# Sequence chain in three token groups of 8, 4 and 4 tiles, two among the frame steps and one among the expert blocks

## What was changed

The loop shrinks from 17 to 10 rounds of 8 steps, so 91 steps are unrolled. The tokens run in three groups of 8, 4 and 4 tiles. A group's whole chain, from the last layer to the router's gates, is cut into units, one for each frame step: the first group starts at unrolled step 8, the second at step 50. The third group's 37 units are placed among the 88 expert blocks, nine blocks for five units. The matmuls that nothing reads are gone. Attention takes two of the former batches at a time, in two units. GpSimd folds the 75 weighted vertices to 38 after its weighting, and VectorE sums 38. The gated expert outputs are summed by halves on GpSimd; before, VectorE reduced them. The low parts of the expert weights are made in eight pieces beside frame steps. The expert blocks are unrolled.

```diff
 REST = NSTEP - LOOP * STEPS
...
+GROUPS = ((0, 8), (8, 4), (12, 4))
...
+BASES = (8, 50)
+PIECES = 4
+CHUNKS = TILES // CHUNK
+MOE_BLOCKS = CHUNKS * NHB
...
+def attend_end(g):
+    return 22 + 2 * pairs_of(g)
+def route_at(g):
+    return attend_end(g) + 4 + 2 * len(token_blocks(g))
...
+def tail_units(k):
+    return [u for u in range(route_at(NG - 1) + 5) if TAIL_BASE + u * 9 // 5 == k]
...
                     pe.wait_ge(g_ready, 2 * (at + s + 1))
                     if not steps or s + 1 < steps:
                         mix((s + 1) % 2)
+                    if s % STEPS == 0 and not (steps and s + STEPS > steps):
+                        if steps:
+                            bank7_read(s)
+                        gx_sums(i + s // STEPS + 1)
                     pe.wait_ge(h2_ready, at + s + 1)
                     layer1(s % 2)
-                    if s % STEPS == 0 and not (steps and s + STEPS > steps):
-                        pe.wait_ge(gx_part2, i + s // STEPS + 1)
-                        if s == 3 * STEPS:
-                            pe.wait_ge(h_new_ready, 1)
-                        gx_sums(i + s // STEPS + 1)
...
-                        beside(s)
-            def half(d):
-                return slice(HC * d, HC * (d + 1))
...
-                return slice(HC * d + p * P, HC * d + (p + 1) * P)
...
+                            unit(g, s - base)
...
+            def scores(g, i):
+                n = batches_before(g) + i
+                pe.wait_ge(kb_ready, 2 * (g + 1))
+                pe.wait_ge(v_ready, 2 * (g + 1))
+                if i:
+                    pe.wait_ge(pt_ready, n)
+                for e in range(2):
...
+            def unit(g, u):
+                end = attend_end(g)
+                if u == 0:
+                    if g == 0:
+                        pe.wait_ge(tail_loaded, 16)
+                        pe.wait_ge(w2_ready, 1)
+                        gx_out(g, u)
+                    last_layer(g)
+                if u == 2:
+                    turn_norm(0, g)
+                if u == 3:
+                    mixer_xc(g)
+                if u == 4:
+                    mixer_z(g)
+                if u == 5:
+                    turn_xc(g)
+                if u == 6:
+                    gx_out(g, u)
...
+                if u == 7:
+                    mixer_out(g)
+                if u == 10:
+                    turn_norm(1, g)
+                if u == 11:
+                    gx_out(g, u)
+                    fc1(g, 0)
+                    fc1(g, 1)
+                if u == 12:
+                    fc1(g, 2)
+                    fc1(g, 3)
+                if u == 13:
+                    gx_out(g, u)
+                    fc2(g)
+                if u == 16:
+                    turn_norm(2, g)
+                if u == 17:
+                    gx_out(g, u)
+                    queries(g, 0)
+                    keys(g, 0)
+                if u == 18:
+                    gx_out(g, u)
+                    queries(g, 1)
+                    keys(g, 1)
+                if u == 19:
+                    gx_out(g, u)
+                    fold_keys(g, 0)
+                    fold_keys(g, 1)
+                if u == 21:
+                    make_values(g)
+                if 22 <= u <= end:
+                    i, later = divmod(u - 22, 2)
+                    if later:
+                        turn_probs(g, i)
+                    elif u < end:
+                        scores(g, i)
+                    if i and not later:
+                        gx_out(g, u)
+                        values(g, i - 1)
+                if u == end + 1:
+                    turn_y(g)
+                if u == end + 2:
+                    project_y(g)
+                for n, block in enumerate(token_blocks(g)):
+                    if u == end + 4 + 2 * n:
+                        turn_tokens(g, block)
+                if u == route_at(g):
+                    router(g)
...
+            def up(k):
+                c, b = divmod(k, NHB)
                 rows = block_of_hidden(b)[0]
+                if b == 0:
+                    pe.wait_ge(f_ready, c * CHUNK // GT + 1)
...
-                        up(i * 2 * NHB + ahead, ahead, slice(at, at + CT) if last else bass.ds(at, CT))
-                    down(i * 2 * NHB + step, step, i)
-                    if first:
-                        beside_experts(step)
-            two_chunks(0, False, True)
...
+            done = 0
+            for j in range(MOE_BLOCKS + LAG):
+                if j < MOE_BLOCKS:
+                    up(j)
+                while done < MOE_BLOCKS and done + down_lag(done) <= j:
+                    down(done)
+                    for u in tail_units(done):
+                        unit(NG - 1, u)
+                    done += 1
...
+            def tile(i, steps, rest):
                 for s in range(steps):
                     k = i * STEPS + s
                     pool.wait_ge(h2_ready, k + 2)
@@ -1052,34 +1033,64 @@
                     pool.tensor_tensor(split(h2w[:, s % 2, :], SF), split(h2[:, s % 2, :], SF),
                                        mean_a[:].rearrange("p (a v) -> p a v", a=1).to_broadcast([P, SF, V]),
                                        ALU.mult).then_inc(h2_free, 1)
+                    pool.wait_ge(h2_free, k + 3)
+                    by_frame = split(h2w[:, s % 2, :], SF)
+                    pool.tensor_tensor(by_frame[:, :, 0:PAIRED], by_frame[:, :, 0:PAIRED], by_frame[:, :, V - PAIRED:V],
+                                       ALU.add).then_inc(h2w_paired, 1)
+                    if rest:
+                        beside(s)
+            def weights_low(n):
...
+                pool.wait_ge(wh_ready, n // 2 + 1)
+                pool.tensor_tensor(lo[:, piece], m(name)[:, piece], hi[:, piece].bitcast(F32),
+                                   ALU.subtract).then_inc(wl_ready, 1)
...
+            def beside(s):
+                if 3 <= s < 3 + 2 * PIECES:
+                    weights_low(s - 3)
+                for g, base in enumerate(BASES):
+                    if s == base + attend_end(g) + 3:
...
-            spread = vb.rearrange("p (n e v) -> p n e v", e=2, v=VW)
-            pool.wait_ge(h_summed, 2)
...
+            def expert_sum(c):
+                two = slice(CHUNK * c, CHUNK * (c + 1))
+                pool.wait_ge(eo_gated, CHUNK * (c + 1))
+                if c * CHUNK == GROUPS[0][0]:
+                    pool.wait_ge(resid_ready, 2)
+                n = NE * C // 2
+                while n >= C:
+                    link(pool.tensor_tensor(eo[:, :, 0:n], eo[:, :, 0:n], eo[:, :, n:2 * n], ALU.add))
+                    n //= 2
+                pool.tensor_tensor(y_tok[:, two, :], eo[:, :, 0:C], h_tok[:, two, :], ALU.add).then_inc(out_ready, 1)
...
+            def vertex_sum(k, par, col, last):
+                if last:
+                    dve.wait_ge(h2_free, k + 3)
+                else:
+                    dve.wait_ge(h2w_paired, k + 1)
+                by_frame = split(h2w[:, par, :], SF)
+                dve.tensor_reduce(sums[:, col], by_frame if last else by_frame[:, :, 0:V - PAIRED], AX.X,
+                                  ALU.add).then_inc(h2w_free, 1)
             for k in range(4):
                 h1_relu(k, k % 2)
...
+            def unit(g, u):
+                end, route = attend_end(g), route_at(g)
+                if u == 0:
+                    h_tokens(g)
+                    measure(g, 1e-5, 1e-5)
+                if u == 1:
+                    h_residual(g)
+                    normalise(g, 2)
+                if u == 3:
+                    layer_norm_x(g)
+                if u == 4:
+                    convolve(g)
+                if u == 5:
+                    skip(g)
+                if u == 6:
+                    gate_y(g)
+                if u == 7:
+                    add_mixer(g)
+                    measure(g, 1e-5)
+                if u == 9:
+                    normalise(g)
+                if u == 10:
+                    add_x(g)
+                if u == 13:
+                    add_mlp(g)
+                    measure(g, 1e-5, 1e-6)
+                if u == 15:
+                    normalise(g, 2)
+                    layer_norm_x(g)
+                if u in (17, 18):
+                    rotate(g, u - 17, False)
+                    rotate(g, u - 17, True)
+                if 22 <= u < end and u % 2 == 0:
+                    shift(g, (u - 22) // 2)
+                if u == (22 + end) // 2:
+                    divide(g, 0)
+                if u == end:
+                    divide(g, 1)
+                if u == end + 2:
+                    add_attention(g)
+                if u == end + 3:
+                    scale_twice(g)
+                for n, block in enumerate(token_blocks(g)):
+                    if u == end + 5 + 2 * n:
+                        tokens_low(block)
+                if u == route:
+                    router_logits(g)
```

(197 more changed lines are left out.)

1126 lines of the change are left out of this document (377 added, 749 removed).

## The computation

```python
x = layer(x, A, W0, ..., relu=True)      # (32, 64, 75, 3) -> 128 channels
x = layer(x, A, W1, ..., relu=True)      # 128 channels
h = layer(x, A, W2, ..., relu=False).mean(axis=2)        # (32, 64, 64)

def mixer_and_mlp(x):
    n = layernorm(x)
    xc, z = split(n @ in_proj.T)
    xc = silu(conv1d(xc) + conv_b); z = silu(z)
    y = cumsum(xc, axis=1) * sum(ssm_B * ssm_C) + xc * ssm_D
    x = x + (y * z) @ out_proj.T
    return x + gelu(layernorm(x) @ fc1.T + fc1_b) @ fc2.T + fc2_b

def attention_and_experts(x):
    q, k, v = rope(rms(x) @ wq.T), rope(rms(x) @ wk.T), rms(x) @ wv.T
    x = x + (softmax(causal(q @ k.T / sqrt(16))) @ v) @ wo.T
    f = rms(x)
    g = normalised_top2(softmax(f @ router.T))
    return x + sum(g[e] * ((silu(f @ w1[e].T) * (f @ w3[e].T)) @ w2[e].T) for e in range(8))

h = h + mixer_and_mlp(layernorm(h))
return h + attention_and_experts(layernorm(h))
```

## Where the time went without the edit

| | before |
|---|---|
| time, median of 3 runs | 925.79 us (924.95 to 926.86) |
| profiled execution, time / span | 925.78 us / 923.9 us |
| mean granted TensorE clock | 0.964 of full speed |
| TensorE busy | 860.0 us, 93% |
| VectorE busy | 672.1 us, 73% |
| ScalarE busy | 576.5 us, 62% |
| GpSimd busy | 350.4 us, 38% |
| GpSimd weighting, line 1052, 128 x 900 | 170 times, 1,952 ns each |
| VectorE sum over vertices, line 1189, 128 x 900 | 171 times, 1,080 ns each |
| chain that ended last | TensorE 78%, VectorE 12%, ScalarE 4% |

### Profiler output for the unedited kernel

The page is one execution under the profiler, slowest core; times in us unless marked ns, Lnnn a source line. Parts: engine busy times, 40 slices in busy tenths (PEclk is TensorE's granted clock), DMA queues, the critical chain, the costliest instruction groups (busy, mean ns, idle before and its releaser), DMA issues.

```text
span 923.9 us, 18107 instructions
## 1 busy us (share of the span) xinstructions
PE 860.0 (93%) x6596; PEld 788.3 (85%) x6596; DVE 672.1 (73%) x1112; ACT 576.5 (62%) x940; POOL 350.4 (38%) x184
## 2 busy tenths in 40 slices
PE   5999999999999999999999999998999678689997
PEld 3899999999999999999999998898877355378996
DVE  4677777777777777777777777768485655667776
ACT  2566666666666666666666667787776444644332
POOL 2355555555555555555555554444344300000000
PEclk8999999999999999999999999999999779769999
DMA  4200100000000000000010000000000000000000
GB/s 146 84 8 21 21 13 7 21 21 12 9 21 21 13 7 21 21 13 7 21 21 11 9 21 19 12 14 15 7 12 1 1 1 1 1 1 1 7 6 12
DMA packets 25179, 15.72 MB, mean 17 GB/s; under 512 B 22210, under 2 KB 23860, under 8 KB 24890
## 3 DMA queue, kind: packets, MB, share of 16 engines
q1 hardware_dynamic: 25146, 15.29, 6.6%
HBM read 11.91 MB, written 3.38 MB: 17 GB/s over the span
## 4 chain that ended last, share of the span: by engine, by line
PE 78%; DVE 12%; ACT 4%; issue 3%; DMA 1%; DVEq 0%; POOL 0%; SPq 0%; ACTq 0%
PE ps L359 37%; PE ps L348 8%; PE ps L368 7%; PE ps L369 7%; PE ps L370 7%; PE ps L725 2%; PE ps L713 1%; DVE buf_r L1171 1%; DVE buf L1451 1%; DVE n_tok L1561 1%; PE ps L576 1%; PE ps L714 1%; PE ps L340 1%; DVE buf L1189 1%; PE ps L486 1%
## 5 line engine op out<-in xcount | busy, mean ns | idle before, releaser
L1052 POOL TENSOR_TENSOR buf<-buf,mean_a 128x900 f32<-128x900 f32 x170 | 331.8, 1952 | 377.5 <-ACT buf L802 370.0
L359 PE MATMUL ps<-gcn_sb,buf 113*128 113x150 f32 x2736 | 391.0, 295 | 7.6 <-DVE buf_r L1171 6.8
L359 PEld LDWEIGHTS ps<-gcn_sb,buf 113*128 113x128 f32 x2736 | 361.0, 190 | 9.6 <-DVE buf_r L1171 7.9
L1171 DVE TENSOR_TENSOR buf_r<-ps,buf_r 128x450 fp32r<-128x450 f32 x342 | 212.9, 626 | 94.6 <-ACT buf_r L786 94.4
L802 ACT ACTIVATE buf<-ps,c,bn_t 128x900 f32<-128x900 f32 x171 | 188.4, 1102 | 108.5 <-PE ps L370 108.2
L786 ACT ACTIVATE buf_r<-ps 128x450 fp32r<-128x450 f32 x342 | 187.0, 548 | 94.9 <-PE ps L359 94.7
L1189 DVE TENSOR_REDUCE buf<-buf 128x900 f32 (+1 forms) x171 | 184.7, 1080 | 2.5 <-POOL buf L1052 2.2
L1176 DVE TENSOR_SCALAR buf<-ps 113x512 f32<-113x512 f32 x140 | 96.6, 690 | 74.5 <-PE ps L348 74.5
L368 PE MATMUL ps<-buf_r,w1g_h 128*128 128x450 f32 x342 | 143.5, 420 | 1.3 <-ACT buf L802 1.3
L369 PE MATMUL ps<-buf_r,w1g_h 128*128 128x450 f32 x342 | 125.6, 367 | 0.0
L370 PE MATMUL ps<-buf_r,w1g_l 128*128 128x450 f32 x342 | 124.9, 365 | 0.0
(11 more groups left out here) (188 smaller groups left out, 628.1 us busy)
## 6 DMA issues: line engine op xcount, KB each, us to landing
gx_rows<-gx_parts SPq DMA_DIRECT2D x22, 126.6 KB, 3.7
buf_g<-gx_rows SPq DMA_DIRECT2D x43, 63.3 KB
moe_sb<-moe SPq DMA_DIRECT2D x1, 2064.0 KB, 10.6
x_tile<-x SPq DMA_DIRECT2D x22, 84.4 KB, 3.5
buf_g<-gx_rows SPq DMA_DIRECT2D x43, 42.2 KB
tail_sb<-tail SPq DMA_DIRECT2D x1, 1269.5 KB, 6.2
buf_g<-gx_rows SPq DMA_DIRECT2D x43, 21.1 KB
gcn_sb<-gcn SPq DMA_DIRECT2D x1, 586.0 KB, 4.2
```

Source lines behind the costliest of these rows:

```text
L359: mm = pe.matmul(g_ps[:, v, at:at + 2 * V], h1[:, par, b, :], g("mix", BR)[:, b % 2 * 2 * V:(b % 2 + 1) * 2 * V], start=(k == 0), stop=(k ...
L1052: pool.tensor_tensor(split(h2w[:, s % 2, :], SF), split(h2[:, s % 2, :], SF), mean_a[:].rearrange("p (a v) -> p a v", a=1).to_broadcast([P ...
L1171: dve.tensor_tensor(gl[:, par, cols], g_ps[:, v, :], gh[:, par, cols].bitcast(F32), ALU.subtract).then_inc(g_ready, 1)
```

## Measured

New time over old: 1.0299, so slower.

The change makes the kernel slower: 953.67 us (median of 4 runs, 952.93 to 954.37) against 925.63 us, a ratio of 1.0299 (95% interval 1.0284 to 1.0315). The profiled execution took 952.93 us, its span is 950.9 us, 27.0 more than before.

What follows compares the result with a forecast made beforehand. The prediction took TensorE to bound the frame steps at 3.75 us each. Frame part to 780 us, eight expert chunks 87, third group 21 of matmuls and 15 of waits, last sum and store 3: 906 us, range 886 to 930.

Steps and rivals of the forecast that it cites:

- an exposed stage: Between the last frame sum and the experts: about 104 us, half empty, which the change removes as a stage.
- the frame steps: Frame part with the first two groups' chains: ends at 720 us, plus 17, plus 47, less some 4: 780.
- the third group among the experts: Last four tiles' chain beside the expert blocks: adds about 21 us of matmuls and 15 of waits.
- the experts themselves: Expert blocks at 10.87 us a chunk: eight chunks are 87 us, and the last sum and store add 3.
- The way to slower: TensorE takes its list in order: 115 new units waiting 0.8 us each add some 40 us, giving 945.
- The chance of 0.19: Chance given to the changed kernel being slower, beside 0.75 for faster and 0.06 for within 0.2%.
- The small bet that the fold fits into a step: GpSimd's fold, 1.0 to 1.6 us behind a weighting of 1.95, fits into a 3.75 us step, barely.

## Looking back

### Why the prediction was wrong

The forecast was 906 us, faster; the kernel took 953.67, 28.0 us slower than before and 48 above the forecast. The mechanism was seen rightly: an exposed stage of 102 us between the frame steps and the experts goes away. What failed are three terms of the sum, all too small: the frame steps by 21 us, the third group among the experts by 15.6 and the experts themselves by 8.3, which make up the 44.9 us between the forecast and the span. Two causes in them had been put at nothing: the table loads, and the relu that went back to VectorE.

**The main cause of the measured outcome is two costs of about 13 us each that the change brings into the stages that remain, on top of a rearrangement that without them gained nothing.** First, the third group's gelu, exponentials and square roots alternate with the experts' silu on ScalarE: 18 table loads of 1,283 ns, 23.1 us, where the blocks need that engine. With functions that need no other table the kernel took 940.4 us, 13.3 less. Second, the unrolled frame steps keep half of the layer 0 relu on VectorE, 0.69 us a step, behind the lumps of the chain (the runs of VectorE operations that its units bring); the kernel before had it on ScalarE in all its unrolled steps but the first few, and the description of the change does not mention it. With the relu on ScalarE again the kernel took 940.8 us, 12.9 less, in runs 9.5 us apart. With both taken away (and GpSimd's fold undone, which alone moved the time by 1.4 us, within the noise) it took 930.5: 23.1 of the 28.0 us are gone, and it is still 4.7 above before. That kernel has other functions than the reference in its last four tiles; it prices the loads and cannot be used as it is.

**The third group: 36 us forecast, 47.3 measured with the group left out, 51.6 by the length of the expert stage.** The forecast had 21 us of matmuls and 15 of waits, and named gelu, exp and silu on ScalarE as a reason for the waits, but did not count the loads. The profile of before showed loads of 1.28 us each, 21 in all. They account for the miss: without them the group costs 34.0 us by the times and 36.7 by the stage, which is the forecast. Part of the price came by way of the clock: the granted clock was 0.89 in the expert stretch and 0.95 with one table, and TensorE's busy time fell by 8.6 us while its idle time fell by 5.4.

**The experts without any group: 90 us forecast, 98.3 measured.** The forecast took the steady pace of 10.87 us a chunk and 3 us for the end. The pace was right: with the third group left out, 161 matmuls ran in 20 us from 826 us on, which is 10.9 us for the 88 of a chunk. But the first 18 us have 104, at a clock of 0.81, where that pace gives 145: 5 us. The rest lies mostly at the end, whose parts no run separates; in the changed kernel, from the last gating to the last addition, GpSimd works 3.1 us in a row.

**The frame steps: to 780 us forecast, 801 measured.** The forecast scaled the first half's price by tiles: 12 tiles for 8, so half as much again. The second group, 4 tiles, was worth 33 us in that sum; leaving it out showed 38.9. By the starts of the changed kernel's frame steps, the 21 steps of mixer, MLP and projections cost some 39 us above the plain pace with 8 tiles and 31 with 4; the attention that follows went more nearly by tiles, 26 and 13. The same number of units stands in line, each with its wait, whatever its width; that this is the reason is argued and not shown. The larger part of the miss is waits for VectorE: TensorE was idle 48.7 us in these steps, for 10.7 before; 32.3 of them were for VectorE's relu and low parts. With the relu on ScalarE it was idle 40.6 us, and the steps were 10.7 us shorter. A few of the 21 us stay open, as the frame steps of two kernels with the same code there ended 6.6 us apart.

**The way to slower was named, with 945 us**: in-order waits of 0.8 us for each of 115 units, with lumps of VectorE work. The waits behind those lumps came, but that way had neither the table loads nor the moved relu in it, so that it came within 9 us is in part luck. The chance of 0.19 was too small, and the range of 886 to 930 us was laid around a sum whose waits were taken from a kernel with the relu on ScalarE. The small bet that the fold fits into a step held: 1.95 and 0.98 us, and the loop at its old pace.

That the exposed stage was worth so little to remove can be seen in its rows: TensorE was busy there for 75.2 of 102 us, 15 of that with matmuls that nothing reads:

```profile
L576 PE MATMUL ps<-w_h,w1g_h 128*128 128x512 f32 x52 | 15.0, 449 | 0.0
```

What could be won was its idle time and these, some 42 us (and what a clock above its 0.80 gives to the matmuls that stay), and here the chain brought waits of its own to the stages it moved into: TensorE's idle time from 338 us to the end rose from 51.5 us to 79.4, while its busy time stayed the same, 534.4 and 533.5. With both costs gone and the fold undone the frame steps were 79 us longer than before and the experts 28, against 102 saved, and TensorE was still idle for 65.7 us, 40.7 of them in the frame steps. Which of the remaining waits could be removed no run shows.

### What to carry to other kernels

When a chain is woven into another stage, count for each engine what the neighbours make it change: a unit on ScalarE with another function costs two table loads, here 2.57 us beside 0.84 us of work. Price the units by their number as well as by their width: by the step times, a group half as wide kept four fifths of the price in the first part of the chain, though the whole group cost 38.9 us for some 65. Removing a stage whose work stays can win little more than its idle time and its useless work, here some 42 us; look where the waits go. An unrolled or changed version of a loop should also be compared line by line with the old one for which engine has which operation; here one eviction had quietly gone back to the busier engine.

### What the runs showed of the hardware

Some of VectorE's operations on SBUF stand still while a GpSimd operation runs. Two stretches of the changed kernel's timeline, VectorE and then GpSimd:

```profile
593.89 0.23 DVE L1420 TENSOR_TENSOR moe_sb<-moe_sb,tail_sb 128x64 f32<-128x64 f32 x1
594.16 0.22 DVE L1421 TENSOR_REDUCE r_c<-moe_sb 128x8 f32<-128x64 f32 x1
594.41 1.95 DVE L1422 TENSOR_TENSOR moe_sb<-tail_sb,r_c 128x64 f32<-128x64 f32 x1
596.39 1.02 DVE L1427 SCALAR_TENSOR_TENSOR moe_sb<-moe_sb 128x64 f32<-128x64 f32 x1
```

```profile
594.33 1.95 POOL L1033 TENSOR_TENSOR buf<-buf,mean_a 128x900 f32<-128x900 f32 x1 [0.55 <-ACT buf L810]
596.36 0.98 POOL L1038 TENSOR_TENSOR buf<-buf 128x444 f32<-128x444 f32 x1
```

The operation of line 1422, 0.23 us at its shortest, took 1.95 and ended 0.08 us after GpSimd's. In the unrolled frame steps 39 operations were lengthened by 32.0 us in sum, each with a GpSimd operation that ended inside it; before, from 560 to 718 us, 4 by 4.9 us. Not touched were the low parts, which have an operand in PSUM (0.61 to 0.63 us in each of 342, before and after), and the sums over the vertices (0.61 to 0.63 us in the unrolled steps).

The Trainium skill, page "SBUF — State Buffer", section "Who interferes with whom", says the same: an instruction of VectorE with two inputs in SBUF contends with one of GpSimd that reads SBUF, and the pair of ports that they share is "an exclusive lock". The trace agrees, with 1.95 us for 0.23. As a forecast of the time it would have misled here: with the fold undone, and the lengthening down to 20.7 us, the kernel was no faster.

A table load took 1.28 us each time. The Trainium skill, page "ScalarE activation tables: per-element evaluation and per-set limits", section "What a function is on this engine", gives 1283 ns for two functions in different sets and none within one; the trace has that figure for all 18 loads among the blocks.

A wait can cost more than its length. When the preparation of the last layer's weights held VectorE at 347 to 353 us, TensorE stood for 4 us, and its next mixing was slow (TensorE's timeline of the changed kernel, then the stretch):

```profile
353.66 0.63 PE L406 MATMUL ps<-w_b,buf_g 128*113 128x128 bf16 x8 [4.01 <-DVE buf L1187]
355.17 4.37 PE L417 MATMUL ps<-gcn_sb,buf 113*128 113x150 f32 x16 [0.88 <-DVE buf_r L1182]
...
361.89 2.27 PE L417 MATMUL ps<-gcn_sb,buf 113*128 113x150 f32 x16
```

```profile
354.00:364.00 10.00, 9.12 (x53) 8.69 (x50) 4.97 (x10) 4.43 (x7) 4.95 (x4) 0.66 0.02 7
```

The 16 matmuls took 4.37 us for 2.27, with a granted clock of 0.66 from 354 to 364 us, a mix of the full level (2.4 GHz) and the half one (1.2 GHz). The two steps from 345.7 us on took 15.8 us for 7.6.
